# A gated feed-forward and attention block on eight cores: Silu as one ScalarE function, fewer TensorE waits, two low parts moved to VectorE

**Profile.** How to read it: one execution, slowest core, us unless ns; L and a number is a source line. 1 busy time by engine, 2 the same in 40 slices (tenths; PEclk the granted TensorE clock), 3 DMA queues, 4 the chain that set the end, 5 groups by cost and what they waited for, 6 DMA issues and landing times.

```text
span 134.1 us, 2302 instructions; the slowest of 8 cores (132.6 to 134.1 us)
## 1 busy us (share of the span) xinstructions
PE 125.5 (94%) x794; PEld 110.6 (82%) x794; DVE 99.6 (74%) x249; ACT 70.3 (52%) x139; POOL 67.1 (50%) x77
## 2 busy tenths in 40 slices
PE   5999897989999999989997989999999999999990
PEld 5978685878888899959876969788899999999980
DVE  0388999667788859789797895859788558888621
ACT  3047899994599122434635165608645531887300
POOL 2222095859799778912722429433319202367520
PEclk9999999999999999999999999999999999999999
DMA  4899950000000000000000000000000000300022
GB/s 130 164 326 294 341 192 2 5 0 0 0 2 0 5 0 0 0 0 5 0 0 0 2 0 5 0 0 0 0 0 0 5 0 0 156 0 5 2 78 78
DMA packets 3034, 6.03 MB, mean 45 GB/s; under 512 B 592, under 2 KB 720, under 8 KB 3024
## 3 DMA queue, kind: packets, MB, share of 16 engines
q1 hardware_dynamic: 3024, 5.90, 14.1%
HBM read 4.85 MB, written 1.05 MB: 44 GB/s over the span
## 4 chain that ended last, share of the span: by engine, by line


## 5 line engine op out<-in xcount | busy, mean ns | idle before, releaser
L408 POOL TENSOR_TENSOR hid_lo<-hid,hid_hi 128x512 fp32r<-128x512 f32 (+1 forms) x30 | 31.7, 1074 | 20.4 <-ACT hid_hi L490 20.3
L396 POOL TENSOR_TENSOR rstd<-var_eps,minus_half 128x2 f32<-128x2 f32 x12 | 9.4, 786 | 31.2 <-DVE var_eps L580 31.2
L481 ACT ACTIVATE gated<-gate_ps 128x512 f32<-128x512 f32 (+1 forms) x30 | 15.3, 509 | 11.5 <-PE gate_ps L706 11.1
L610 DVE SCALAR_TENSOR_TENSOR gated<-gated,gate_ps 128x512 f32<-128x512 f32 (+1 forms) x30 | 17.3, 577 | 5.3 <-ACT gated L481 4.9
L619 DVE TENSOR_TENSOR hid<-gated,up_ps 128x512 f32<-128x512 f32 (+1 forms) x30 | 17.4, 579 | 0.8
L706 PE MATMUL gate_ps<-xt_hi,gate_up_hi 128*128 128x512 f32 (+1 forms) x62 | 16.9, 355 | 0.0
L490 ACT ACTIVATE hid_hi<-hid 128x512 fp32r<-128x512 f32 (+1 forms) x30 | 15.9, 541 | 1.4 <-DVE hid L619 1.2
L706 PE MATMUL gate_ps<-xt_lo,gate_up_hi 128*128 128x512 f32 (+1 forms) x62 | 16.5, 347 | 0.0
L706 PE MATMUL up_ps<-xt_hi,gate_up_hi 128*128 128x512 f32 (+1 forms) x62 | 16.3, 344 | 0.0
L706 PE MATMUL up_ps<-xt_lo,gate_up_hi 128*128 128x512 f32 (+1 forms) x62 | 16.2, 343 | 0.0
L574 DVE BATCH_NORM_STATS2 bn<-resid 128x6 f32<-128x256 f32 x24 | 9.0, 417 | 5.7 <-DMA resid<-x 5.5
(11 more groups left out here) (130 smaller groups left out, 330.1 us busy)
## 6 DMA issues: line engine op xcount, KB each, us to landing
gate_up_int<-gate_up SPq DMA_DIRECT2D x6, 256.0 KB, 6.3
resid<-x SPq DMA_DIRECT2D x4, 256.0 KB, 5.7
turned_qk<-down SPq DMA_DIRECT2D x1, 768.0 KB, 9.5
cross<-qkv SPq DMA_DIRECT2D x2, 256.0 KB, 9.5
rope_sb<-rope SPq DMA_DIRECT2D x1, 512.0 KB, 10.1
out<-resid SPq DMA_DIRECT2D x1, 512.0 KB, 2.6
out<-resid SPq DMA_DIRECT2D x2, 256.0 KB, 2.0
prob<-qkv SPq DMA_DIRECT2D x1, 256.0 KB, 10.1
```

Source lines behind the costliest of these rows:

```text
L396: nc.gpsimd.tensor_tensor(rstd[:, half], var_eps[:, half], minus_half[:], ALU.pow).then_inc(rstd_ready, 1)
L408: nc.gpsimd.tensor_tensor(hid_tile(hid_lo, m), hid[:, m % 3, tokens], hid_tile(hid_hi, m).bitcast(F32), ALU.subtract).then_inc(hid_lo_read ...
L481: nc.scalar.activation(gated[:, m % 2, tokens], gate_ps[m % 2][:, tokens], ACT.Tanh, scale=0.5 * WEIGHT_SCALE).then_inc(tanh_ready, 1)
L610: nc.vector.scalar_tensor_tensor(gated[:, m % 2, tokens], gated[:, m % 2, tokens], 1.0, gate_ps[m % 2][:, tokens], ALU.add, ALU.mult).then ...
```

**Timings so far.**

| what | value |
|---|---|
| time, median of 3 runs (lowest to highest) | 135.7 us (135.33 to 136.01) |
| profiled execution: its own time, its span | 135.94 us, 134.1 us |
| TensorE busy, VectorE, ScalarE, GpSimd | 94%, 74%, 52%, 50% of the span |
| granted TensorE clock of the cores | 0.996 to 1.000 |
| holes of TensorE over 0.2 us, 10 to 125 us | 0.36 at 14.3, 0.78 at 21.7, 0.51 at 27.6, 0.23 at 58.1, 0.69 at 73.7, 0.39 at 79.0 |
| ScalarE tanh of 512 tokens; VectorE gate step; VectorE product; GpSimd low part | 0.60; 0.68; 0.69; 1.30 us |
| two normalisations of a tile by VectorE at 8.68 us | 0.73 us |
| ScalarE idle after chunk 11's high part, up to 49.41 us | 5.12 us |
| TensorE transposes of norm 5, first half | begin 106.64 us, behind matmuls without a hole |

**Task.**

```python
x = L0_attn_x                                   # (16, 512, 256) float32
x = x + 0.5 * ffn(layernorm(x), w_gate, w_up, w_down)
x = x + attention(layernorm(x), wq, wk, wv)     # rotary embedding, softmax over 512 keys
x = x + 0.5 * ffn(layernorm(x), w_gate, w_up, w_down)

def ffn(x, w_gate, w_up, w_down):               # int32 weights, scaled by 1/127, hidden size 768
    h = silu(x @ wg.T) * (x @ wu.T)
    return h @ wd.T
```

**Modification.**

- The gates of streams 0, 1 and 3 go through ScalarE's Silu, and the VectorE step `(tanh + 1) * gate` is gone from them; stream 2 keeps tanh and the VectorE step, now called `opening`. The scale of `fed` follows (0.5 instead of 0.25 where Silu is whole, with one power of the weight scale less).
- Three one-column activations load tables: Silu at the start, Exp after `hidden_hi 11`, Silu again after `exponent 1 3`.
- VectorE makes the low parts of chunks 4 and 5, after `hidden 5`; GpSimd makes the others.
- Waits of TensorE on counts that an earlier wait covers, by a record of counts reached, are not issued.

```diff
+EXP_STREAM = 2
+def by_tanh(m):
+    return stream_of(m) == EXP_STREAM
+FED_SCALE = [0.25 * WEIGHT_SCALE ** 3 if stream == EXP_STREAM else 0.5 * WEIGHT_SCALE ** 2 for stream in range(STREAMS)]
 STEPS: scalar
+    hidden_hi 10, hidden_hi 11, exp_table, rotated_hi 0 0, values_hi 0, rotated_hi 0 1, norm_hi 3 0,
...
-    prob_hi 1 2, exponent 1 3, normalise 5 0, prob_hi 1 3, norm_hi 5 0, tanh 18, tanh 19, normalise 5 1, tanh 20,
+    prob_hi 1 2, exponent 1 3, silu_table, normalise 5 0, prob_hi 1 3, norm_hi 5 0, silu 18, silu 19, normalise 5 1, silu 20,
 STEPS: vector
-    statistics 1 0, silu 0, hidden 0, normalise_early 1 0, silu 1, hidden 1, statistics 1 1, silu 2, hidden 2,
-    norm_lo 1 0, silu 3, normalise_early 1 1, hidden 3, silu 4, hidden 4, norm_lo 1 1, silu 5, hidden 5, silu 6,
+    statistics 1 0, hidden 0, normalise_early 1 0, hidden 1, statistics 1 1, hidden 2, norm_lo 1 0,
+    normalise_early 1 1, hidden 3, hidden 4, norm_lo 1 1, hidden 5, hidden_lo 4, hidden_lo 5, fed 0 0, hidden 6,
 STEPS: gpsimd
-    hidden_lo 3, hidden_lo 4, hidden_lo 5, qkv_weight_lo 0, hidden_lo 6, inverse_std 2 0, qkv_weight_lo 1,
+    hidden_lo 3, qkv_weight_lo 0, hidden_lo 6, inverse_std 2 0, qkv_weight_lo 1, qkv_weight_lo 2, inverse_std 2 1,
...
             def wait(semaphore, count, whole):
-                eng.wait_ge(semaphore, run * whole + count)
+                if reached.get(semaphore, 0) < run * whole + count:
+                    eng.wait_ge(semaphore, run * whole + count)
+                    reached[semaphore] = run * whole + count
...
+        def gated_done(m):
+            return (opened, with_gate_by(True, m) + 1, TANHS) if by_tanh(m) else (silu_ready, with_gate_by(False, m) + 1, SILUS)
+        def lo_done(m):
+            return (hid_lo_by_vector, with_lo_by(True, m) + 1, LO_VECTOR) if m in LO_BY_VECTOR else (hid_lo_ready, with_lo_by(False, m) + 1, LO_POOL)
...
+            def open_table(n, func):
+                nc.scalar.activation(table_probe[:, n:n + 1], ones[:], func)
...
-                def tanh(m):
+                def gate(m):
                     wait(gate_ready, m + 1, CHUNK_STEPS)
                     reuse(hid_ready, m - 1, CHUNK_STEPS)
                     tokens = tokens_of(halves_of(m))
-                    nc.scalar.activation(gated[:, m % 2, tokens], gate_ps[m % 2][:, tokens], ACT.Tanh,
-                                         scale=0.5 * WEIGHT_SCALE).then_inc(tanh_ready, 1)
+                    if by_tanh(m):
+                        nc.scalar.activation(gated[:, m % 2, tokens], gate_ps[m % 2][:, tokens], ACT.Tanh,
+                                             scale=0.5 * WEIGHT_SCALE).then_inc(tanh_ready, 1)
+                    else:
+                        nc.scalar.activation(gated[:, m % 2, tokens], gate_ps[m % 2][:, tokens], ACT.Silu,
+                                             scale=WEIGHT_SCALE).then_inc(silu_ready, 1)
...
+            act.wait_ge(made, 4)
+            open_table(0, ACT.Silu)
             both_runs(act, "scalar", program)
...
                 def hidden(m):
-                    wait(silu_ready, m + 1, CHUNK_STEPS)
+                    wait(*gated_done(m))
                     wait(up_ready, m + 1, CHUNK_STEPS)
-                    reuse(hid_lo_ready, m - 2, CHUNK_STEPS)
+                    if m > 2 and m - 3 not in LO_BY_VECTOR:
+                        wait(*lo_done(m - 3))
...
+                def hidden_lo(m):
+                    wait(hid_hi_ready, m + 1, CHUNK_STEPS)
+                    tokens = tokens_of(halves_of(m))
+                    nc.vector.tensor_tensor(hid_tile(hid_lo, m), hid[:, m % 3, tokens], hid_tile(hid_hi, m).bitcast(F32),
+                                            ALU.subtract).then_inc(hid_lo_by_vector, 1)
 TensorE
             def program(run):
-                wait, reuse = waits(pe, run)
+                reached = {}
+                wait, reuse = waits(pe, run, reached)
+                def known(semaphore, count, whole):
+                    reached[semaphore] = max(reached.get(semaphore, 0), run * whole + count)
...
                 def chunk(m):
-                    if run == 0 and stream == 0:
-                        pe.wait_ge(gate_up_ready, h + 1)
+                    if run == 0 and 0 < m < CHUNKS:
+                        wait(gate_up_ready, m + 1, CHUNKS)
+                        if m > 1:
+                            known(*gated_done(m - 2))
...
-                        wait(hid_lo_ready, chunk_step(stream, h, t) + 1, CHUNK_STEPS)
+                        wait(*lo_done(chunk_step(stream, h, t)))
```

More of the change, by code:

```diff
@@ L65, in halves_of, with with_gate_by @@
     return (0, 1) if m < FULL_STEPS else ((m - FULL_STEPS) // CHUNKS,)
+def by_tanh(m):
+    return stream_of(m) == EXP_STREAM
+def with_gate_by(tanh, m):
+    return sum(by_tanh(k) == tanh for k in range(m))
 def tokens_of(halves):
@@ L143 @@
     "scalar": steps_of("""
[L144 to L150, removed]
+    gate_up_weight_hi 0, norm_hi 0 0, norm_hi 0 1, gate_up_weight_hi 1, silu 0, gate_up_weight_hi 2, silu 1,
+    hidden_hi 0, gate_up_weight_hi 3, norm_hi 1 0, silu 2, hidden_hi 1, gate_up_weight_hi 4, silu 3, hidden_hi 2,
+    gate_up_weight_hi 5, down_weight_hi 0, silu 4, down_weight_hi 1, qkv_weight_hi 0, down_weight_hi 2,
+    hidden_hi 3, norm_hi 1 1, silu 5, hidden_hi 4, weight_check 0, hidden_hi 5, silu 6, weight_check 1,
+    qkv_weight_hi 1, weight_check 2, qkv_weight_hi 2, hidden_hi 6, silu 7, normalise 2 0, norm_hi 2 0, hidden_hi 7,
+    silu 8, normalise 2 1, silu 9, hidden_hi 8, norm_hi 2 1, silu 10, weight_check 3, hidden_hi 9, silu 11,
+    weight_check 4, hidden_hi 10, hidden_hi 11, exp_table, rotated_hi 0 0, values_hi 0, rotated_hi 0 1, norm_hi 3 0,
     exponent 0 0, prob_hi 0 0, exponent 0 1, prob_hi 0 1, exponent 0 2, norm_hi 3 1, exponent 0 3, prob_hi 0 2,
@@ L176 @@
-    fed 3 0, silu 29, hidden 29, fed 3 1, fed 3 2, fed 3 3
+    statistics 1 0, hidden 0, normalise_early 1 0, hidden 1, statistics 1 1, hidden 2, norm_lo 1 0,
+    normalise_early 1 1, hidden 3, hidden 4, norm_lo 1 1, hidden 5, hidden_lo 4, hidden_lo 5, fed 0 0, hidden 6,
+    fed 0 1, statistics 2 0, fed 0 2, hidden 7, fed 0 3, statistics 2 1, norm_lo 2 0, hidden 8, hidden 9, norm_lo 2 1,
+    hidden 10, hidden 11, rope_products 0 0, rope_products 0 1, fed 1 0, fed 1 1, statistics 3 0, values_lo 0,
@@ new lines @@
+    key_lo 0, fed 1 2, fed 1 3, normalise_early 3 0, row_max 0 0, norm_lo 3 0, statistics 3 1, row_max 0 1,
+    prob_lo 0 0, normalise_early 3 1, row_max 0 2, attended 0 0, prob_lo 0 1, row_max 0 3, norm_lo 3 1, attended 0 1,
+    statistics 4 0, prob_lo 0 2, rope_products 1 0, prob_lo 0 3, attended 0 2, attended 0 3, statistics 4 1,
+    norm_lo 4 0, rope_products 1 1, norm_lo 4 1, values_lo 1, opening 12, total, hidden 12, key_lo 1, opening 13,
+    row_max 1 0, hidden 13, row_max 1 1, opening 14, hidden 14, opening 15, hidden 15, prob_lo 1 0, opening 16,
@@ L177 @@
+    hidden 16, opening 17, hidden 17, attended 1 0, prob_lo 1 1, row_max 1 2, attended 1 1, statistics 5 0,
+    row_max 1 3, prob_lo 1 2, fed 2 0, fed 2 1, attended 1 2, prob_lo 1 3, fed 2 2, norm_lo 5 0, attended 1 3,
+    statistics 5 1, fed 2 3, hidden 18, hidden 19, hidden 20, hidden 21, norm_lo 5 1, hidden 22, flag, hidden 23,
+    hidden 24, hidden 25, hidden 26, hidden 27, hidden 28, fed 3 0, hidden 29, fed 3 1, fed 3 2, fed 3 3
 """),
@@ L179, with with_lo_by @@
     inverse_std 0 0, inverse_std 0 1, inverse_std 1 0, inverse_std 1 1, hidden_lo 0, hidden_lo 1, hidden_lo 2,
-    hidden_lo 3, hidden_lo 4, hidden_lo 5, qkv_weight_lo 0, hidden_lo 6, inverse_std 2 0, qkv_weight_lo 1,
[L181 to L186, removed]
+    hidden_lo 3, qkv_weight_lo 0, hidden_lo 6, inverse_std 2 0, qkv_weight_lo 1, qkv_weight_lo 2, inverse_std 2 1,
+    hidden_lo 7, value_bias 0, hidden_lo 8, hidden_lo 9, hidden_lo 10, hidden_lo 11, rotate 0 0, rotate 0 1,
+    query_lo 0, inverse_std 3 0, inverse_std 3 1, value_bias 1, inverse_std 4 0, rotate 1 0, inverse_std 4 1,
+    query_lo 1, rotate 1 1, hidden_lo 12, hidden_lo 13, hidden_lo 14, hidden_lo 15, hidden_lo 16, hidden_lo 17,
+    inverse_std 5 0, inverse_std 5 1, hidden_lo 18, hidden_lo 19, hidden_lo 20, hidden_lo 21, hidden_lo 22,
+    hidden_lo 23, hidden_lo 24, hidden_lo 25, hidden_lo 26, hidden_lo 27, hidden_lo 28, hidden_lo 29
 """),
 }
+LO_BY_VECTOR = [m for kind, *at in STEPS["vector"] if kind == "hidden_lo" for m in at]
+def with_lo_by(vector, m):
+    return sum((k in LO_BY_VECTOR) == vector for k in range(m))
 PREPARATION = {"gate_up_weight_hi", "down_weight_hi", "qkv_weight_hi", "qkv_weight_lo", "weight_check", "total"}
@@ L218, in build @@
         ones = sb("ones", [P, 1])
+        table_probe = sb("table_probe", [P, 3])
         minus_half = sb("minus_half", [P, 2])
@@ L271, in build @@
         turned, turned_hi, turned_lo = sem("turned"), sem("turned_hi"), sem("turned_lo")
```

(62 more changed lines are left out.)

27 lines of the change are left out of this document (7 added, 20 removed).

**Effect.** The kernel needs nearly the same time, 0.47% less.

The changed kernel takes 135.07 us (median of 12 runs, 134.77 to 135.39); the kernel before, in the same rounds, 135.70 us (135.33 to 136.09). The ratio is 0.9953 (95% interval 0.9941 to 0.9966): 0.63 us faster, where 1.1 us was forecast. The profiled execution took 135.39 us with spans of 132.5 to 133.5 us.

What follows compares the result with a forecast made beforehand. TensorE was taken as the bound, busy 125.5 of 134.1 us. Holes gain 1.7 us, with waits 1.8, less 0.75 for the second table load: about 1.1 us faster, 134.6 us, between 133.5 and 135.8.

Steps and rivals of the forecast that it cites:

- Only holes of TensorE count: Whole kernel: less VectorE work buys time only where a TensorE hole hangs on VectorE or GpSimd, all in the first 28 us.
- the shorter gate chain: End of the span: TensorE has no hole there, so the shorter chain was forecast to give nothing.
- The first hole: Transposes at 14.28 us start 0.5 us late, after a VectorE gate step of 0.69 ahead of the normalised tile.
- The second hole: At 21.71 us about 1.05 us are lost to two normalisations beside GpSimd subtractions; 0.6 counted as gained.
- The third hole: At 27.58 us about 0.65 is lost to GpSimd's low part of chunk 5; on VectorE, 0.6 gained.
- Waits left out: TensorE waits no longer issued: about 0.1 us gained.
- The second table load: Ahead of the normalisation at 105.12 us: a 1.28 us load against 0.4 us of slack, some 0.75 lost.
- The load before the first exponent: Falls into 5.12 us in which ScalarE idles, and costs nothing.
- The danger named ahead: Copies or normalisations force further 1.28 us loads between 12 and 28 us; three give about 137 us; slower 0.11.
- what is gained at a hole stays gained: Premise of the sum: closed holes up to 28 us counted as 1.7 us gained, with ScalarE busy 14.8 of 16 us.

**Why the prediction was right about the direction and too high about the size.**

**The main cause of the outcome.** VectorE, freed from the gate step, closed the holes of TensorE in the first stream; ScalarE, which has to feed the same stretch, and a table load in a busy place gave most of it back. Start to start of the same matmuls, the kernel gained 1.79 us up to chunk 5 and 0.76 at the first `down`, 2.55 in all, lost 1.06 between chunk 5 and chunk 8 and 0.87 at the table load; that leaves 0.6, and 0.63 us were measured (135.70 to 135.07 us, ratio 0.9953, interval 0.9941 to 0.9966). Both losses were shown by taking them away: with ScalarE's steps from 19 to 29 us in another order, the same work, the kernel took 134.05 us; with the load moved three steps back in ScalarE's order, into idle time, 134.12 us. And with the VectorE gate step put back into streams 0 and 1 of a kernel with all its waits, the time rose from 135.06 to 136.29 us, above that of the kernel before.

**Only holes of TensorE count, and they lie in the first 28 us: held.** VectorE lost 10.9 us of work over the span, and the time fell by 0.63 us. With the tiles at the addresses of the kernel before, the matmuls took as long as before from chunk 8 up to the second attention's last turn (71.87 us) and from its third weighing to the end (23.34 against 23.33 us), where the forecast had said that the shorter gate chain gives nothing.

**The first hole, 0.5 us, ahead of the transposes at 14.28 us: right.** The way from chunk 0 to those transposes shrank by 0.44 us; 0.16 more came within the turn itself (0.36 us instead of 0.52 to the next chunk), where TensorE no longer waits between the two tiles. Of what is left of the gain before the second hole, 0.15 us, about 0.1 is the pace of the matmuls, told below.

**The second hole, 0.6 of its 1.05 us: too low.** It closed wholly, 1.04 us. The forecast saw that the two normalisations would still run beside GpSimd, and they did (1.71 us, not 0.73), but they started 1.8 us earlier, and that was enough to be done when TensorE came. A slow instruction off the path costs nothing; it should have been asked when it ends, not how long it takes.

**The third hole, at 27.58 us within the first `down`, 0.6 us for the low parts on VectorE: right in size, not in course.** That `down` got 0.76 us shorter; with the gate steps of streams 0 and 1 back on VectorE and the low parts still moved, 0.63, of which 0.2 to 0.3 was lost again ahead of chunk 8. The two low parts didn't take 0.7 us each, though: beside GpSimd's q weights they took 2.05 us together, with GpSimd silent 1.31.

**Waits left out, 0.1 us: nothing.** With all of them issued again the kernel took 135.06 us, and the way from the first chunk to the last matmul was 0.03 us shorter. That the waits cost nothing because what they ask for was there long before is argued, not measured.

**The second table load, 0.75 us: right mechanism, somewhat low.** It cost 0.87 us, 0.92 with the tiles at the addresses of the kernel before. The forecast's own terms, a load of 1.28 us less 0.4 of slack, make 0.88 and not 0.75. That this meets the measured figure is in part luck, as both terms were too small: the load and its probe push the normalisation by 1.4 us, and some 0.5 of that is slack. TensorE loses 0.54 us ahead of the transposes and 0.33 between the two tiles. The load before the first exponent, in 5 us of idleness, cost nothing, as forecast: with and without it the way from chunk 8 to the last turn took 71.55 and 71.53 us. The Trainium skill, page "ScalarE: Activation LUTs", section "What ACT_TABLE_LOAD costs", gives 1283 ns for the load, with which the 1.28 us of the trace agree, and about 2.66 us for every switch with a drain added. Here the next activation starts 1.29 us after the load began (104.59 against 103.30 us), so the measured price is about half that sum.

**The danger named ahead, further table loads of 1.28 us between 12 and 28 us: it didn't come.** The changed kernel makes three loads in all, at 0.73, 42.43 and 103.30 us; copies, roundings and normalisations between the Silus caused none.

**The step that failed: that what is gained at a hole stays gained.** The sum added the closed holes and subtracted one cost. It even had the number that speaks against it, ScalarE busy for 14.8 of 16 us in that stretch, and used it only for the case of further table loads. When TensorE arrives 1.8 us earlier at chunk 5, every engine that feeds it has to have that much slack. VectorE had got it; ScalarE, in a fixed order behind weights that nobody needed yet, began to round the turned tile at 21.79 us, though it was ready by 20.3, and TensorE's chunk 6 began only at 22.43. That took 0.44 and 0.34 us ahead of and within chunk 6 and 0.28 on the way to chunk 8, 1.06 us in all; with ScalarE's steps in the other order all of it came back (1.06 us on the way from the first chunk to the last matmul). Since the closed holes brought more than forecast (2.55 against 1.7 us), the sum missed by less than this term.

**A term that the sum lacked: the pace of TensorE.** Where matmuls follow one another freely, the 512-column matmuls got faster, from 233.5 to 227 ns, the 256-column ones slower, from 117 to 120 ns. Over the kernel the two nearly cancel (120.03 us from the first chunk to the last matmul against 120.11 with the old addresses), so it changed the result by no more than 0.1 us; yet the 512-column matmuls of chunks and projections alone gained 0.58 us and the 256-column ones alone lost 0.80, each about as much as the whole measured gain. It came from where the tiles lie: with the small tile that the table-loading activations write allocated behind the others, and no instruction changed, the kernel took 135.02 us and both distances were those of before. The 0.32 us gained from chunk 8 up to the second attention's last turn and the 0.36 us lost from its third weighing on come from there; with all waits issued both were still present, so they are not the waits', and without the run with the tile moved they could have been put down to Silu.

**What stays open.** Which tile's address sets the pace, and what about the address, wasn't tried. ScalarE's other order and the later table load were run one at a time, not together; if their gains add up, an estimate from the two is about 133.1 us (135.07 less 1.02 and 0.95). In the other order the gate of chunk 5 came earlier and the q weights later, and which of the two matters more is not shown.

**What to carry to other kernels.**

Before you count a closed hole as gained, go to the next step of the engine that the hole belonged to and read for each engine that feeds it when it would be ready there; an engine without idle time in that stretch can give the gain back, as here, and here a mere reordering (weights that nobody needs yet behind tiles that someone waits for) kept it. An extra step belongs where its engine is idle and the next thing it makes is late: the same table load cost 0.9 us or nothing, three steps apart. Where matmuls in a stretch without waits change their distance between two kernels, compare the addresses of the tiles too, and not the code alone.

**What the runs showed of the hardware that was not expected.**

- One tile of three float32 columns, allocated ahead of the others, changed the distance of matmuls that follow one another freely, on all eight cores: 512 columns from 232 and 235 ns in turn to a steady 227, 256 columns from 113 to 123 (mean 117) to a steady 120. With the tile behind the others, and not an instruction changed, both went back.
- VectorE's subtraction of two tiles in SBUF is held up by GpSimd's: two of them took 2.05 and 2.13 us beside it, 1.31 us alone. In both cases the pair ended 1.15 us after GpSimd's instruction did (25.66 against 24.51 us, 25.65 against 24.50), so that hardly anything of it was done beside GpSimd. That agrees with the Trainium skill, page "SBUF — State Buffer", section "SBUF: two separate sides", by which the two engines share a pair of ports and a VectorE instruction with two SBUF inputs waits for one of GpSimd that reads there.
- The change left the matmuls of TensorE with 168 waits instead of 269; with 270 waits again, the way from the first chunk to the last matmul was 0.03 us shorter (120.00 against 120.03 us), not longer, and the cores of one run differ by more than that (119.96 to 120.07 us).
